# A gated delta-rule decoder on one core: weights split per product, the output turned in two halves, one projection ahead of the gram in the first step of a head

## The edit

Five things are edited together. The weights are split by product (six pieces of 128x4x128, the last two for the gates), each as soon as PE is done with the old piece, and their fetch is one group of four transfers a pass earlier. The scaled output is written and turned in two halves, the second after the first `y_part`. In the first pass of a head projection 0 stands ahead of the gram. The squares for the lengths of k and q are written over their own PSUM rows, and the tile `junk` is gone. GpSimd's halo copies of the projections 2 and 3 are made after the first two pieces of the weights.

```diff
@@ -88,8 +88,8 @@
                 setup(nc, a, t, banks, scratch, sems(prep, SETUP_SEMS))
             for name, *shape in (("kq0", B, 2, C), ("kq1", B, 2, C), ("vT", HJ, B, C), ("sz0", B, HJ, DH), ("sz1", B, HJ, DH),
                                  ("xb", 4, B, C + TAPS - 1), ("conv", 4, B * C), ("halo", 4, B, TAPS - 1),
-                                 ("w_raw", 2, 6, 128), ("decay", HJ, B, C), ("E", HJ, B, C),
-                                 ("M", B, HJ, C), ("P0", B, HJ, C), ("P1", B, HJ, C), ("sums", 8), ("junk", 8, C), ("small0", 72),
+                                 ("w_raw", KT, 6, 128), ("decay", HJ, B, C), ("E", HJ, B, C),
+                                 ("M", B, HJ, C), ("P0", B, HJ, C), ("P1", B, HJ, C), ("sums", 8), ("small0", 72),
                                  ("small1", 72), ("K0", B, DH), ("K1", B, DH), ("Vn0", B, HJ, DH), ("Vn1", B, HJ, DH),
                                  ("ends0", HJ, B), ("ends1", HJ, B),
                                  ("Tc", 8, Q), ("Uc", 8, Q), ("Xc", 8, Q), ("xf", 8, 64), ("S", B, HJ, DH), ("R", B, HJ, DH),
@@ -275,20 +275,19 @@
     by_unit = lambda bank: bank[:].rearrange("p (u s) -> p u s", u=8)
 
     def sync(sp):
-        def fetch_w(h, k):
-            if 4 * h + k >= 2:
-                sp.wait_ge(on["w_lo"], 4 * h + k - 1)
-            sp.dma_start(t["w_raw"][:, k % 2], a["w_proj"][h, :, k]).then_inc(on[f"d_w{k % 2}"], 16)
-
+        def fetch_w(h):
+            if h:
+                sp.wait_ge(on["w_lo"], 6 * h)
+            for k in range(KT):
+                sp.dma_start(t["w_raw"][:, k], a["w_proj"][h, :, k]).then_inc(on["d_w"], 16)
+
+        fetch_w(0)
         for r in range(-3, NS):
             s, p, n, i = r + 1, r + 2, r + 3, r
             if 0 <= i and i % NC == 0:
                 if i:
                     sp.wait_ge(on["out_proj"], 4 * i)
                 sp.dma_start(t["wout"][:], a["w_out"][i // NC]).then_inc(on["d_wout"], 16)
-            if n < NS and n % NC == 0:
-                fetch_w(n // NC, 0)
-                fetch_w(n // NC, 1)
             if 0 <= p < NS and p % NC == 0:
                 if p:
                     sp.wait_ge(on["tap"], 12 * p)
@@ -322,9 +321,8 @@
                     sp.wait_ge(on["z"], 2 * n)
                 for part in ("hi", "lo"):
                     sp.dma_start(t[f"x_{part}"][:].rearrange("p k b t -> p (k b t)").bitcast(F32), scratch[f"x_{part}"][n % NC]).then_inc(on["d_x"], 16)
-            if n < NS and n % NC == 0:
-                fetch_w(n // NC, 2)
-                fetch_w(n // NC, 3)
+            if 0 <= r and n + 1 < NS and (n + 1) % NC == 0:
+                fetch_w((n + 1) // NC)
 
     def tensor(pe):
         def turn_kq(s):
@@ -459,13 +457,12 @@
                     mm = pe.matmul(banks[4 + half][:, i * 256:(i + 1) * 256], lhsT=two("K", s)[:, b], rhs=De[:, b], start=True, stop=True)
                 mm.then_inc(on["SD"], 1)
 
-        def turn(s):
-            for j in range(HJ):
-                pe.wait_ge(on["og"], 2 * s + j + 1)
-                pe.wait_ge(on["on"], s + 1)
-                for b in range(B):
-                    mm = pe.transpose(banks[6 + j][:, b * C:(b + 1) * C], R[:, b, j], eye)
-                mm.then_inc(on["on_turned"], 1)
+        def turn(s, j):
+            pe.wait_ge(on["og"], 2 * s + j + 1)
+            pe.wait_ge(on["on"], 2 * s + j + 1)
+            for b in range(B):
+                mm = pe.transpose(banks[6 + j][:, b * C:(b + 1) * C], R[:, b, j], eye)
+            mm.then_inc(on["on_turned"], 1)
 
         def out(s, b):
             if b < 2:
@@ -486,7 +483,7 @@
                 pe.wait_ge(on["z_read"], 2 * (s - 1) + j + 1)
             if j == 0:
                 pe.wait_ge(on["d_x"], 32 * (s + 1))
-                pe.wait_ge(on["w_lo"], 4 * (s // NC) + 4)
+            pe.wait_ge(on["w_lo"], 6 * (s // NC) + j + 1)
             for i, (k, p, q) in enumerate(TERMS):
                 mm = pe.matmul(banks[j % 2][:].rearrange("p (b t) -> p b t", b=B), lhsT=t[f"w_{p}"][:, k, j, :], rhs=t[f"x_{q}"][:, k],
                                start=i == 0, stop=i == len(TERMS) - 1)
@@ -496,6 +493,8 @@
             half, i = divmod(b, 2)
             if i == 0:
                 pe.wait_ge(on["y"], 4 * s + 3 + half)
+            if b == 0:
+                pe.wait_ge(on["w_lo"], 6 * (s // NC) + 6)
             for n, (k, p, q) in enumerate(TERMS):
                 mm = pe.matmul(banks[half][:, i * 256:(i + 1) * 256], lhsT=t[f"x_{p}"][:, k, b, :], rhs=t[f"w_{q}"][:, k, 4:6, :],
                                start=n == 0, stop=n == len(TERMS) - 1)
@@ -508,9 +507,11 @@
                 turn_kq(r + 1)
             if state:
                 read(r)
+            if ahead and r % NC == 0:
+                project(r + 2, 0)
             if solve:
                 gram(r + 1)
-            if ahead:
+            if ahead and r % NC:
                 project(r + 2, 0)
             if state:
                 delta(r)
@@ -532,9 +533,12 @@
             if ahead:
                 gate(r + 2, 3)
             if state:
-                turn(r)
+                turn(r, 0)
             if solve:
                 y_part(r + 1, 0)
+            if state:
+                turn(r, 1)
+            if solve:
                 x_part(r + 1, 1)
             if state:
                 out(r, 0)
@@ -563,9 +567,10 @@
                     act.activation(K[:].rearrange("p b d -> p (b d)"), bank[:], ACT.Copy).then_inc(on["K_read"], 1)
                     if s:
                         act.wait_ge(on["n2"], s)
+                    act.wait_ge(on["K_read"], s + 1)
                 for b in range(B):
-                    n = 4 * k + b
-                    op = act.activation(t["junk"][:, n], bank[:, b * C:(b + 1) * C], ACT.Square, accum_out=t["sums"][:, n:n + 1])
+                    n, row = 4 * k + b, bank[:, b * C:(b + 1) * C]
+                    op = act.activation(row, row, ACT.Square, accum_out=t["sums"][:, n:n + 1])
                 op.then_inc(on["squares"], 1)
 
         def by_token(s):
@@ -594,7 +599,7 @@
             for half in range(2):
                 act.wait_ge(on["QS"], 2 * later(s) + half + 1)
                 act.wait_ge(on["cum"], s + 1)
-                act.wait_ge(on["on"], s)
+                act.wait_ge(on["on"], 2 * s)
                 for i in range(4):
                     u = 4 * half + i
                     op = act.activation(O[:, u // HJ, u % HJ], banks[6 + half][:, i * C:(i + 1) * C], ACT.Copy, scale=cum(s)[:, u:u + 1])
@@ -642,9 +647,10 @@
             act.wait_ge(on["TR"], 2 * s + 2)
             if s:
                 act.wait_ge(on["on_turned"], 2 * s)
-            for u in range(8):
-                op = act.activation(R[:, u // HJ, u % HJ], O[:, u // HJ, u % HJ], ACT.Copy, scale=t["ron"][:, u:u + 1])
-            op.then_inc(on["on"], 1)
+            for j in range(HJ):
+                for b in range(B):
+                    op = act.activation(R[:, b, j], O[:, b, j], ACT.Copy, scale=t["ron"][:, HJ * b + j:HJ * b + j + 1])
+                op.then_inc(on["on"], 1)
 
         def turn(s):
             for j in range(HJ):
@@ -686,12 +692,15 @@
             act.activation(two("sz", s)[:, 2 * half:2 * half + 2].rearrange("p b j d -> p (b j d)"), banks[half][:],
                            ACT.Silu).then_inc(on["z_read"], 1)
 
-        def split(s, k):
+        def split(s, j):
+
             if s % NC == 0:
-                if s:
+                if s and j < 4:
+                    act.wait_ge(on["proj"], 4 * (s - 1) + j + 1)
+                elif s:
                     act.wait_ge(on["z"], 2 * s)
-                act.wait_ge(on[f"d_w{k % 2}"], 16 * (2 * (s // NC) + k // 2 + 1))
-                act.activation(t["w_hi"][:, k], t["w_raw"][:, k % 2], ACT.Copy).then_inc(on["w_hi"], 1)
+                act.wait_ge(on["d_w"], 16 * KT * (s // NC + 1))
+                act.activation(t["w_hi"][:, :, j], t["w_raw"][:, :, j], ACT.Copy).then_inc(on["w_hi"], 1)
 
         for r in range(-3, NS):
             state, solve, ahead, fresh = r >= 0, 0 <= r + 1 < NS, 0 <= r + 2 < NS, r + 3 < NS
@@ -711,11 +720,18 @@
                 update(r)
             if ahead:
                 silu(r + 2, 0)
+            if fresh:
+                split(r + 3, 0)
+                split(r + 3, 1)
+            if ahead:
                 project(r + 2, 2)
             if state:
                 lengths(r)
             if ahead:
                 project(r + 2, 3)
+            if fresh:
+                split(r + 3, 2)
+            if ahead:
                 gate(r + 2, 0)
             if state:
                 normed(r)
@@ -727,18 +743,15 @@
             if ahead:
                 gate(r + 2, 1)
             if fresh:
-                split(r + 3, 0)
+                split(r + 3, 3)
+                split(r + 3, 4)
+                split(r + 3, 5)
             if solve:
                 join_a(r + 1)
             if ahead:
                 silu(r + 2, 3)
-            if fresh:
```

(41 more changed lines are left out.)

## The program it belongs to

```python
def reference(x, ctx, ...):                     # x: (4, 512, 512)
    x = layernorm(x + attn(x))                  # the part that the change touches
    x = layernorm(x + wkv(x, ctx))
    return layernorm(x + routed_ffn(x))

def attn(h):                                    # 16 key heads, 32 value heads, 128 wide
    mixed = h @ w_qkv                           # q, k and two v per key head
    z, b, a = h @ w_z, h @ w_b, h @ w_a
    q, k, v = split(silu(causal_conv(mixed, conv_w, taps=4)))
    q, k = l2norm(q) * 128 ** -0.5, l2norm(k)
    beta, g = sigmoid(b), -exp(A_log) * softplus(a + dt_bias)
    for t in range(512):                        # state St: 128 x 128 for each value head
        St = St * exp(g[t])
        St = St + outer(k[t], (v[t] - k[t] @ St) * beta[t])
        o[t] = q[t] @ St
    og = o * silu(z)
    on = og * rsqrt(mean(og * og) + eps) * norm_w
    return on @ w_out
```

## The kernel as it stood

| | |
|---|---|
| Median of three runs | 3341.63 us |
| The profiled execution's own time | 3339.74 us, span 3338.0 us |
| Mean granted clock of TensorE | 0.969 |
| Busy: PE, DVE, ACT, POOL | 3061.1, 2671.6, 1857.7, 567.6 us |
| PE in the same | 92% of the span |
| One pass inside a head (start of `turn_kq` to the next) | 1509.88 to 1553.21: 43.3 us |
| One projection, twelve matmuls on PE | 1557.35 to 1560.27: 2.9 us |
| PE idle ahead of the gram in a first pass of a head (1555.54), until the squares were done | 1.28 us |
| `w_lo` on POOL, 64 pieces of 128x768 | 1.82 us each (median) |
| `w_hi` on ACT, 64 pieces of 128x768 | 0.83 us each (median) |
| ACT idle ahead of `w_hi`, until `w_raw` had landed | 67.9 us in 18 times |

### Profiler output for the unedited kernel

How to read it: one execution, slowest core, us unless ns; L and a number is a source line. 1 busy time by engine, 2 the same in 40 slices (tenths; PEclk the granted TensorE clock), 3 DMA queues, 4 the chain that set the end, 5 groups by cost and what they waited for, 6 DMA issues and landing times. The chain is left out here.

```text
span 3338.0 us, 75945 instructions
## 1 busy us (share of the span) xinstructions
PE 3061.1 (92%) x28176; PEld 2378.9 (71%) x28176; DVE 2671.6 (80%) x6397; ACT 1857.7 (56%) x6019; POOL 567.6 (17%) x861
## 2 busy tenths in 40 slices
PE   2799999999999999999999999999999999738999
PEld 0677777777777777777777777777777777525665
DVE  5588888888787878787888888888888788679984
ACT  3365666655565555666665665656666565433332
POOL 0120111111111211121211121111111111053320
PEclk7899999999999999999999999999999999858999
DMA  5433333233333233332333332323332332020000
GB/s 211 132 94 90 98 87 104 65 97 93 99 91 99 87 93 93 99 86 84 90 90 100 90 98 87 96 84 104 88 96 71 99 93 89 12 89 23 23 13 19
DMA packets 398179, 288.22 MB, mean 86 GB/s; under 512 B 230098, under 2 KB 361298, under 8 KB 379860
## 3 DMA queue, kind: packets, MB, share of 16 engines
q1 hardware_dynamic: 397812, 283.36, 28.3%
HBM read 232.58 MB, written 50.73 MB: 85 GB/s over the span
## 5 line engine op out<-in xcount | busy, mean ns | idle before, releaser
L943 DVE SCALAR_TENSOR_TENSOR conv<-xb,convw,conv 128x512 f32<-128x512 f32 x768 | 571.9, 750 | 114.2 <-ACT conv L665 97.5
L479 PE MATMUL bank<-wout,onT 128*128 128x512 f32 x1024 | 511.2, 622 | 0.8 <-issue 0.8
L491 PE MATMUL bank<-x_hi,w_hi 128*128 128x512 f32 x1024 | 430.8, 421 | 18.8 <-POOL w_lo L1013 16.1
L491 PE MATMUL bank<-x_hi,w_lo 128*128 128x512 f32 x1024 | 401.6, 392 | 0.0
L491 PE MATMUL bank<-x_lo,w_hi 128*128 128x512 f32 x1024 | 400.1, 391 | 0.0
L661 ACT ACTIVATE xb<-bank 128x512 f32<-128x512 f32 x256 | 164.8, 644 | 365.4 <-PE bank L491 365.4
L500 PE MATMUL bank<-w_hi,x_hi 128*128 128x256 f32 x1024 | 296.3, 289 | 1.8 <-ACT conv L665 1.8
L500 PE MATMUL bank<-w_lo,x_hi 128*128 128x256 f32 x1024 | 289.5, 283 | 0.0
L500 PE MATMUL bank<-w_hi,x_lo 128*128 128x256 f32 x1024 | 289.1, 282 | 0.0
L479 PEld LDWEIGHTS bank<-wout,onT 128*128 128x128 f32 x1024 | 175.1, 190 | 140.8 <-issue 127.1
L1008 POOL COPY halo<-xb 128x12 f32<-128x12 f32 x256 | 74.4, 291 | 1120.2 <-ACT xb L661 1120.2
(11 more groups left out here) (231 smaller groups left out, 7222.5 us busy)
## 6 DMA issues: line engine op xcount, KB each, us to landing
x_hi<-x_hi_scratch SPq DMA_DIRECT2D x64, 1024.0 KB, 5.0
x_lo<-x_lo_scratch SPq DMA_DIRECT2D x64, 1024.0 KB, 8.2
decay<-decay_scratch SPq DMA_DIRECT2D x64, 512.0 KB, 5.7
M_scratch<-M SPq DMA_DIRECT2D x128, 256.0 KB, 2.3
w_raw<-in_w_proj SPq DMA_DIRECT2D x64, 384.0 KB, 4.7
Tc<-T_scratch SPq DMA_DIRECT2D x64, 128.0 KB, 2.4
wout<-in_w_out SPq DMA_DIRECT2D x16, 512.0 KB, 3.2
xT<-in_x_chunks SPq DMA_DIRECT2D x1, 4096.0 KB, 12.7
```

The lines of the kernel that those rows point to most:

```text
L479: mm = pe.matmul(banks[4 + b][:], lhsT=onT[:, j, b, :], rhs=t["wout"][:, j, :], start=j == 0, stop=j == 1)
L491: mm = pe.matmul(banks[j % 2][:].rearrange("p (b t) -> p b t", b=B), lhsT=t[f"w_{p}"][:, k, j, :], rhs=t[f"x_{q}"][:, k], start=i == 0, st ...
L943: dve.scalar_tensor_tensor(out=y3, in0=xb[:, :, i:i + C], scalar=t["convw"][:, j, i:i + 1], in1=y3, op0=ALU.mult, op1=ALU.add).then_inc(on ...
```

## Measured

The edit saved 1.8% of the run time.

The kernel after takes 3282.29 us, the median of four runs (3279.05 to 3284.96), against 3340.74 us for the kernel before beside it: the ratio is 0.9822, with a 95% interval of 0.9805 to 0.9839. The change gains 58 us where 39 were forecast, and the time lies just under the range of 3284 to 3324. The profiled execution has a span of 3278.2 us at a mean granted clock of 0.968 (before: 3338.0 at 0.969).

A forecast was written before the change was run, and what follows sets the result against it. TensorE was taken to bound the kernel, busy 3061.1 of 3338.0 us, so only PE's gaps count. The terms 22 + 19 + 4 + 8 + 6 - 20 gave a 39 us gain: 3302 us, range 3284 to 3324.

The forecast's parts named there:

- the terms put at 22, 19 and 4, 8 and 6 us: Gains in PE's waits: Tc before x_part 22 us, the gram's squares 19 and 4, the turn's R 8, the start 6.
- The term for VectorE: PE's acc waits, probably behind a head's first pass: gains return there and the gram starts later; 20 us charged as loss.
- off the path after the start: Weights split on ScalarE and GpSimd were claimed not to be on the kernel's critical path once the start is over.
- 6 at the start: PE's 16.1 us wait for all of w_lo: only the first piece needed, x arrives last; 6 us gained.
- 4 of the squares: The gram's remaining waits for squares: the weight split, no longer held up on ACT by late transfers, clears perhaps 4 us.
- 22 us from the wait for Tc: In x_part's wait, the turn's second half fills the gap; after ACT's copy, 0.35 us a pass, 22 us gained.
- 8 from the wait for the scaled output: The turn's 20.0 us wait for R: needing four scaled tiles instead of eight should save about 8 us.
- put at 19 us: At 15 head starts, a 2.9 us projection before the gram covers its wait for squares, 1.28 us each: 19 us.
- the strongest way to the other side: Later gram delays the solve's DRAM round trip in first passes, output products wait for the late half-turn: 3352 us; slower 0.04.

## Afterwards

### Why the prediction was wrong

The kernel went from 3340.74 to 3282.29 us, a gain of 58 us where 39 were forecast, out of the range. The main cause is the weights' part: alone it gave 34 us, and PE's waits for acc, 28.2 us, went to nothing with it. Turning the output in two halves alone gave 32, and projection 0 ahead of the gram alone 9.5; the parts overlap. The direction was forecast right, and so was most of the gains: the terms put at 22, 19 and 4, 8 and 6 us came out, in PE's waits, at 18.1, 23.6, 10.1 and 3.1, together 55 for 59. The term for VectorE failed, and it is most of the miss: for the 20 us that were charged, 28.2 were gained and some 23 of other waits added.

**The failed step: the split of the weights was called off the path after the start, and the waits for acc were charged as a loss.** PE waited 28.2 us for acc, 15 times 1.88. The prediction put these waits behind the first pass of each head and took VectorE's own load for the cause, so it expected that what PE gains would come back there as waits, and charged 20 us. In fact they stand at the start of the third of a head's four passes, and the end of the second, where the next head's weights are split, makes them. The whole third pass was 3.5 us longer than its neighbours, and two effects of the weight split lay there one over the other:

- *GpSimd's pieces of w_lo held VectorE up.* Two scans took 3.92 us instead of 2.33 and two tiny copies 1.77 instead of 0.29 while a piece ran, with no semaphore waited for. With the pieces of the kernel before cut to 8 columns, and nothing else changed, the wait for acc went to nothing, the third pass from 46.70 to 44.58 us, and the kernel from 3345.34 to 3318.04.
- *ScalarE waited for the last piece of w_raw* (3.87 us in the pass looked at), whose transfer waits for a buffer that GpSimd must free first. This delayed k's and q's squares and so the gram. It was mostly hidden behind the wait for acc: only with GpSimd's pieces short did it show, as 8 us more of waits for the squares.

The change removes both, as its weights are fetched ahead in one group and split in smaller pieces elsewhere. The weights' part alone took the kernel from 3343.04 to 3309.14 us, where the prediction counted 10 us for it (6 at the start, 4 of the squares), and no wait for acc was left. That is the largest part of the outcome, and the source of what lies beyond the forecast. New waits of 23 us did come, but mostly elsewhere and for another reason: in the second pass, where the pieces now hold up VectorE. That their sum is near the 20 charged is luck.

The Trainium skill, page "SBUF — State Buffer", section "Who interferes with whom", says that a VectorE instruction with two SBUF inputs contends with a GpSimd instruction that reads SBUF. It also calls the shared port pair an exclusive lock. The traces agree: a scan with two SBUF inputs grows from 1.21 to 2.79 us, that is by 1.58, beside a GpSimd piece of 1.82 us, and with pieces of 1.27 us the scans lose only 1.04.

**The new place of the pieces was not the gain.** With everything else as after, but the pieces again at the end of the pass, the kernel took 3266.66 us, 16 less than after. In the middle of the pass they hit VectorE's convolution taps (one takes 1.80 us instead of 0.75) and copies on the way of the solve, and the second pass is 1.5 us a head longer than before. At the end, with `w_raw` already there and pieces of 1.27 us in place of 1.82, they cost 11.3 us of waits for acc in all. With the pieces of the kernel after cut to 8 columns it took 3251.82 us, so they still cost some 30 us.

**Turning the output in two halves: as forecast.** The prediction took 22 us from the wait for Tc (33.3 us, filled by the second half of the transposes, with some lost to ScalarE's late copy) and 8 from the wait for the scaled output: 30 us. Alone the edit took the kernel from 3343.04 to 3311.38. The 33.3 us became 13.8 (15.2 in the whole change) ahead of the output products, and the other wait fell from 20.0 to 9.9.

**Projection 0 ahead of the gram: the wait went as forecast, the time did not follow in full.** It was put at 19 us. Alone it gave 9.5 (3333.56 us; ratio 0.9976, interval 0.9960 to 0.9991, that is 3 to 13 us). The squares' wait fell by 22.0 us, more than forecast, but VectorE's products from the later gram brought 4.2 us of new waits, and the first pass shrank by 0.86 us a head where 1.28 were counted. In the trace of it the granted clock also fell to half in ten third passes against two before, each about 0.9 us longer by it; the rest of the shortfall is not explained. The later gram did not, as the strongest way to the other side had it, delay the solve's transfers: no wait for Tc's transfer grew.

**The start: 3 us, not 6.** PE's first wait fell from 16.1 to 13.0 us, and as forecast it is x that arrives last.

The three parts alone multiply to 0.9907 x 0.9916 x 0.9976 = 0.9800, a little under the 0.9822 of all together (0.9805 to 0.9839), and each factor has an interval as wide as that. A reason why they may overlap: the turn alone shortens the third pass by 0.94 us, and the fourth by only 0.40, and the weights' part takes the gap of the third pass too.

Left open: in the kernel after PE pauses four times, 1.3 to 1.9 us, within the second `y_part` of a second pass with no releaser in the profile. That pass varies from 43.5 to 47.3 us where it splits weights, and takes 42.8 in the last head, where it does not. The two longest, 47.3 and 47.1 us, are those in which the granted clock fell to half right after such a pause. The pauses are gone when the pieces are short or late. Each begins within half a microsecond of the end of a load of instructions (16 KB, queue q8). One such load runs from 740.13 to 741.03 and the pause from 740.55 to 742.45, while other transfers keep the 16 DMA engines fully busy (share 1.00 from 738 to 741). In the kernels with the pieces short or late the load in the same passes comes some 5 us earlier, as those transfers begin. So a late load of code is a candidate, and not shown. The size of the pieces was not varied by itself, nor was the earlier fetch; that the late pieces cost less than those of before is put down to their size by arithmetic alone. Nor were the squares over PSUM run apart from the weights; with the weights' part alone PE waits for them 1.55 us in a first pass instead of 1.28.

### What to carry to other kernels

Before work on an engine that is 17% busy is called free, compare the durations of its neighbours' instructions inside and outside its busy stretches, pass by pass. An instruction that is longer with no wait before it is being held up, and that never shows in a list of waits. Where one pass of a cycle is longer than its neighbours, find what else the program does there before a cause is named; and where two delays end at the same place, removing one gives only the part by which it was the later.

### What the runs showed of the hardware that was not expected

- A GpSimd subtraction of 128x768 (1.82 us alone) holds up even the shortest of VectorE's instructions between SBUF tiles: a copy of 128x4 took up to 1.70 us instead of 0.16, a scan 2.79 instead of 1.21. Those of 128x128 that read PSUM were not held: eight took 2.14 us beside a piece and 2.15 without. GpSimd is held up too: two pieces in a row took 4.55 us instead of 3.56, and the longest piece 2.73.
- An interruption costs PE more than its idle time. At the start of the third pass 1.88 and 0.27 us of waits put the first projection 2.86 us later after the start of the pass than in the second pass (8.72 against 5.86 us). The ends of matmuls are modelled, so the idle time is less sure than the 2.86.
- A wait of PE of under 2 us can be followed by half the clock. In the kernel before the granted clock fell from 2.4 to 1.2 GHz after two of the 15 waits of 1.88 us for acc, with projection 0 ahead of the gram after ten of the same 15, and with the output turned in halves after none. Over 13 runs of the kernel before the fastest, 3336.41 us, had a mean granted clock of 0.969 and the slowest, 3356.63 us, 0.964.
